# Audio tower: frames laid out by phase of the hop, contiguous stationary slices for the token products

### What is the reference?

```python
idx = jnp.arange(N)[:, None] * HOP_FRAMES + jnp.arange(PATCH_FRAMES)[None, :]
patches = mel[:, :, idx]                        # 8 frames, hop 4
x = jnp.einsum('bnp,pd->bnd', patches, W) + b   # p = 80 * 8 = 640, d = 256
h = x_hat * gamma + beta                        # after a layer norm
# h = h + attention(layernorm(h)): 16 heads, p = softplus(scores) ** 2, causal, p / sum(p)
# h = h + ffn(layernorm(h)): 8 experts, top 2, a capacity for each expert
```

### Which lines change?

The host lays the frames out by phase of the hop: 4 phases x 80 mels = 320 rows, with the columns counting hops. The rows are cut into two chunks of 128 and one of 64; the chunk of 64 stands twice, on partitions 0 to 63 and 64 to 127. A token needs the columns j and j + 1, so a stationary slice is 124 neighbouring columns. `xa` holds the high parts of the chunks 0 and 1, `xb` their low parts; in chunk 2 the lower copy holds the high part and the upper copy the low part, so that one product takes both. A tile has 17 products instead of 16: one for the bias, and for each of two shifts three for each full chunk and two for the mixed chunk. The copies that stacked 40 rows in each buffer are gone, the frames of a pair come by one DMA instead of four, and the two bias vectors have rows of their own, made on VectorE.

```diff
-            xa = sb("xa", [P, XCOLS], F32R)
-            xb = sb("xb", [P, XCOLS], F32R)
+            xa = sb("xa", [P, CHUNKS, XC], F32R)
+            xb = sb("xb", [P, 2, XC], F32R)
...
-            def patches(t, k, f):
-
-                rows = STACK + 1 if f == 0 else STACK
-                at = MID + f - HOP if k == 1 and f >= HOP else HOP * T * k + f
-                return t[:rows, at:at + HOP * (T - 1) + 1:HOP]
+            def patches(t, k, chunk, shift):
+
+                at = MID if k == 1 and shift else T * k + shift
+                return t[:, chunk, at:at + T]
...
-                def stack(n):
-
-                    h = STACK - MELS
-                    sp.wait_ge(xh_made, n)
-                    sp.dma_start(words(xa[MELS:STACK, :]), words(xa[0:h, :])).then_inc(x_stacked, 16)
-                    sp.dma_start(words(xb[MELS:STACK, :]), words(xa[h:MELS, :])).then_inc(x_stacked, 16)
-
-                def load_x(n2, parts):
+                def load_x(n2, src):
 
                     sp.wait_ge(xl_made, n2)
-                    for cols, src in parts:
-                        sp.dma_start(cols, src).then_inc(x_loaded, 16)
+                    sp.dma_start(xin, src).then_inc(x_loaded, 16)
...
-                    pool.tensor_tensor(xb[:MELS, cols], xraw[:MELS, cols], xa[:MELS, cols].bitcast(F32),
-                                       ALU.subtract).then_inc(xl_made, 1)
+                    if half == 0:
+                        pool.tensor_tensor(xb[:], xin[:, 0:2], xa[:, 0:2].bitcast(F32), ALU.subtract).then_inc(xl_made, 1)
+                    else:
+                        pool.tensor_tensor(xa[:, 2], xin[:, 2], xa[:, 2].bitcast(F32), ALU.subtract).then_inc(xl_made, 1)
...
-                        pool.wait_ge(mel_moved, 96)
-                        pool.wait_ge(setup_moved, 64)
                         pool.memset(words(big[:]), 0.0).then_inc(q_cleared, 1)
...
-                    act.activation(xa[:MELS, cols], xraw[:MELS, cols], ACT.Copy).then_inc(xh_made, 1)
+                    if half:
+                        act.activation(xa[:, 2], xin[:, 2], ACT.Copy, scale=lower[:, 0:1]).then_inc(xh_made, 1)
+                    else:
+                        act.activation(xa[:, 0:2], xin[:, 0:2], ACT.Copy).then_inc(xh_made, 1)
...
-                        pe.wait_ge(x_stacked, n * 32 + 32)
                         pe.wait_ge(xl_made, 2 * n + 2)
...
-                        last = products(o, [(patches(a, k, f), m[:STACK + (1 if f == 0 else 0), f, :])
-                                            for f in range(TAPS) for a, m in ((xa, mel_wa), (xb, mel_wb))])
+                        terms = [(one_rows[:, :], bias_rows[:, 0, :])]
+                        for shift in range(2):
+                            for chunk in range(2):
+                                f = shift * CHUNKS + chunk
+                                high, low = patches(xa, k, chunk, shift), patches(xb, k, chunk, shift)
+                                terms += [(high, mel_wh[:, f, :]), (low, mel_wh[:, f, :]), (high, mel_wl[:, f, :])]
+                            f = shift * CHUNKS + 2
+                            mixed = patches(xa, k, 2, shift)
+                            terms += [(mixed, mel_wh[:, f, :]), (mixed, mel_wl[:, f, :])]
+                        last = products(o, terms)
```

More of the change, by code:

```diff
@@ L52, in wait_apart, with audio_tower @@
     eng.sem_inc(passed, 1)
-def audio_tower(nc, x, tok_w, tok_b, gamma, beta, wqk_t, wv_t, wp_t, b_proj, wr_t, b_router, w_in, w_out,
+def audio_tower(nc, x, tok_w, biases, gamma, beta, wqk_t, wv_t, wp_t, wr_t, b_router, w_in, w_out,
                 out, tokens_dram, table_dram):
-    B, MELS, FRAMES = x.shape
+    PAIRS, _, CHUNKS, XC = x.shape
     D = tok_w.shape[2]
[L59 to L62, removed]
+    T = 124
+    N = (XC - T - 1) // 2
+    B = 2 * PAIRS
     NP = 2 * N
-    T = 124
     TILES = NP // T
@@ L80, in audio_tower @@
     SCALE = HS ** -0.5
[L81 to L88, removed]
+    XCOLS = CHUNKS * XC
+    KMIX = P // 2
+    MID = 2 * N + 1
+    assert CHUNKS == 3 and TILES == 3 and N - T == T // 2 and XC == MID + T
     UNITS = 12
@@ L145, in audio_tower @@
             token_id = sb("token_id", [P, TILES])
-            mel_wa = sb("mel_wa", [P, TAPS, D], F32R)
-            mel_wb = sb("mel_wb", [P, TAPS, D], F32R)
-            bias_raw = sb("bias_raw", [1, 2, D])
+            mel_wh = sb("mel_wh", [P, 2 * CHUNKS, D], F32R)
+            mel_wl = sb("mel_wl", [P, 2 * CHUNKS, D], F32R)
+            bias_raw = sb("bias_raw", [P, 2, D])
+            bias_rows = sb("bias_rows", [P, 2, D], F32R)
+            lower = sb("lower", [P, 1])
             qk_wh = sb("qk_wh", [P, CT, 2 * D], F32R)
@@ L154, in audio_tower @@
             p_wl = sb("p_wl", [P, 4, D], F32R)
-            p_bias = sb("p_bias", [P, D], F32R)
             one_rows = sb("one_rows", [P, T], F32R)
@@ L184, in audio_tower @@
             probs = [probs_all[:, i, :] for i in range(RING)]
[L186 to L192, removed]
+            stage = probs_all[:].rearrange("p r q -> p (r q)")
+            xin = xraw[:, 0:XCOLS].rearrange("p (t c) -> p t c", t=CHUNKS)
             u = sb("u", [P, 4, NP])
@@ L239, in audio_tower @@
             pool_setup = sem("pool_setup")
-            mel_moved = sem("mel_moved")
-            setup_moved = sem("setup_moved")
             x_loaded = sem("x_loaded")
@@ L245, in audio_tower @@
             xl_made = sem("xl_made")
-            x_stacked = sem("x_stacked")
             tok_done = sem("tok_done")
@@ L354, in unit @@
                 return w // 6, w // 3 % 2, w % 3
-            def patches(t, k, f):
-                rows = STACK + 1 if f == 0 else STACK
-                at = MID + f - HOP if k == 1 and f >= HOP else HOP * T * k + f
-                return t[:rows, at:at + HOP * (T - 1) + 1:HOP]
+            def patches(t, k, chunk, shift):
+                at = MID if k == 1 and shift else T * k + shift
+                return t[:, chunk, at:at + T]
             def frames(n):
[L364 to L371, removed]
+                return x[n] if isinstance(n, int) else x[bass.ds(n, 1)].rearrange("a p t c -> (a p) t c")
             block = mem.enter_context(nc.Block())
@@ L376, in _ @@
             def _(sp):
[L378 to L381, removed]
-                    sp.dma_start(cols, src).then_inc(x_loaded, 16)
-                sp.wait_ge(own, 3)
-                sp.dma_start(words(xa[STACK:STACK + 1, :]), words(one_line)).then_inc(mel_moved, 16)
-                sp.dma_start(words(xb[STACK:STACK + 1, :]), words(one_line)).then_inc(mel_moved, 16)
+                sp.dma_start(stage[:, 0:2 * CHUNKS * D].rearrange("p (f d) -> p f d", f=2 * CHUNKS),
+                             tok_w).then_inc(patch_w_loaded, 16)
+                for row in (0, 32):
+                    sp.dma_start(bias_raw[row:row + 1], biases).then_inc(patch_w_loaded, 16)
+                sp.dma_start(xin, frames(0)).then_inc(x_loaded, 16)
                 sp.dma_start(wr[:], wr_t.rearrange("(c p) e -> p c e", p=P)).then_inc(w_loaded, 16)
@@ L389, in _ @@
                 sp.dma_start(bet[:], beta.partition_broadcast(P)).then_inc(w_loaded, 16)
[L390 to L394, removed]
                 def later_setup():
[L398 to L401, removed]
                     sp.wait_ge(w_stage_free, 1)
@@ L488, in body @@
                         move_rden(i - 1)
-                    if here(i + 2):
-                        stack(count(2 * i + 6))
                     if isinstance(i, int) and i == -2:
+                        sp.wait_ge(dve_setup, 2)
                         sp.dma_start(stage[:, 0:CT * 2 * D].rearrange("p (c n) -> p c n", c=CT),
@@ L546, in x_lo @@
                     need(pool, tok_done, 2 * n)
-                    cols = slice(half * (XCOLS // 2), (half + 1) * (XCOLS // 2))
-                    pool.tensor_tensor(xb[:MELS, cols], xraw[:MELS, cols], xa[:MELS, cols].bitcast(F32),
-                                       ALU.subtract).then_inc(xl_made, 1)
+                    if half == 0:
+                        pool.tensor_tensor(xb[:], xin[:, 0:2], xa[:, 0:2].bitcast(F32), ALU.subtract).then_inc(xl_made, 1)
+                    else:
+                        pool.tensor_tensor(xa[:, 2], xin[:, 2], xa[:, 2].bitcast(F32), ALU.subtract).then_inc(xl_made, 1)
                 def affine(n, beta_too):
@@ L629, in _ @@
                 act.wait_ge(pool_setup, 11)
+                act.wait_ge(dve_setup, 2)
                 def x_hi(n, half):
                     if half == 0:
-                        act.wait_ge(x_loaded, n * 64 + 64)
+                        act.wait_ge(x_loaded, n * 16 + 16)
                         need(act, tok_done, 2 * n)
-                    cols = slice(half * (XCOLS // 2), (half + 1) * (XCOLS // 2))
-                    act.activation(xa[:MELS, cols], xraw[:MELS, cols], ACT.Copy).then_inc(xh_made, 1)
+                    if half:
```

(50 more changed lines are left out.)

### What did one profiled run look like?

One profiled execution on the slowest core, in us unless ns is written; L12 is line 12 of the kernel. 1 busy time (PEld: TensorE's weight loads), 2 busy tenths in 40 slices (PEclk: granted clock), 3 DMA queues, 4 the chain that ended last, 5 costly groups with the idle time before them and its releaser, 6 DMA issues. The chain is left out here.

```text
span 1535.0 us, 24170 instructions
## 1 busy us (share of the span) xinstructions
PE 1237.4 (81%) x8256; PEld 1063.6 (69%) x8256; DVE 889.8 (58%) x2137; ACT 688.1 (45%) x1250; POOL 658.9 (43%) x564
## 2 busy tenths in 40 slices
PE   2378889788788877978798797986416999999997
PEld 2367668577576756757577585774315999999997
DVE  4554766767648676774867667674423444544442
ACT  0156555655546554564655555574302333333230
POOL 4331332543526434351643525442354545554533
PEclk9679789798887987878898897996657999999999
DMA  5111222222322222222222221211312323343422
GB/s 127 48 50 33 59 75 45 61 57 57 73 43 52 61 53 59 44 67 50 49 57 56 73 50 40 52 33 30 89 21 75 81 33 89 93 96 93 103 28 26
DMA packets 77618, 91.48 MB, mean 60 GB/s; under 512 B 27065, under 2 KB 65888, under 8 KB 77368
## 3 DMA queue, kind: packets, MB, share of 16 engines
q1 hardware_dynamic: 60120, 77.53, 19.4%
q0 software_dynamic: 17408, 12.85, 6.6%
HBM read 36.93 MB, written 20.01 MB: 37 GB/s over the span
## 5 line engine op out<-in xcount | busy, mean ns | idle before, releaser
L574 POOL TENSOR_SCALAR_AFFINE_SELECT probs_all<-probs_all 128x512 f32<-128x512 f32 (+1 forms) x192 | 131.8, 687 | 533.0 <-ACT probs_all L707 532.1
L1082 PE MATMUL score<-big,kh 128*128 128x372 f32 (+1 forms) x640 | 225.5, 440 | 114.0 <-DVE probs_all L930 99.5
L1082 PEld LDWEIGHTS score<-big,kh 128*128 128x128 f32 x640 | 128.6, 232 | 167.8 <-DVE probs_all L930 128.1
L930 DVE SCALAR_TENSOR_TENSOR probs_all<-score,probs_all 128x744 f32<-128x744 f32 (+1 forms) x192 | 158.6, 826 | 84.0 <-ACT probs_all L703 57.4
L699 ACT ACTIVATE probs_all<-score 128x744 f32<-128x744 f32 (+1 forms) x192 | 135.3, 705 | 113.5 <-PE score L1082 112.5
L1387 POOL DMA_INDIRECT out<-y,lists x64 | 116.0, 1813 | 141.6 <-DVE y L1480 131.0
L1082 PE MATMUL work<-mel_wa,xa 120*124 120x256 f32 (+1 forms) x384 | 150.6, 392 | 29.9 <-DMA xb<-xa 29.9
L920 DVE TENSOR_SCALAR probs_all<-probs_all 128x744 f32<-128x744 f32 (+1 forms) x192 | 149.8, 780 | 27.5 <-ACT probs_all L699 27.4
L703 ACT ACTIVATE probs_all<-probs_all 128x744 f32<-128x744 f32 (+1 forms) x192 | 142.0, 739 | 48.8 <-DVE probs_all L920 44.9
L589 POOL DMA_INDIRECT table<-entry,place_i x96 | 127.1, 1324 | 59.1 <-issue 33.8
L1082 PE MATMUL work<-mel_wb,xb 120*124 120x256 f32 (+1 forms) x384 | 150.9, 393 | 0.0
(11 more groups left out here) (176 smaller groups left out, 3053.3 us busy)
## 6 DMA issues: line engine op xcount, KB each, us to landing
big<-q_hl SPq DMA_DIRECT2D x256, 46.5 KB, 2.2
probs_all<-in_w_in SPq DMA_DIRECT2D x8, 1024.0 KB
xraw<-in_w_out SPq DMA_DIRECT2D x8, 1024.0 KB
h_next<-h SPq DMA_DIRECT2D x16, 372.0 KB
h_kept<-h_next SPq DMA_DIRECT2D x16, 372.0 KB
out<-h SPq DMA_DIRECT2D x16, 372.0 KB
tokens<-xn SPq DMA_DIRECT2D x16, 372.0 KB
xa<-xa SPq DMA_DIRECT2D x16, 310.6 KB
```

Of the source, the lines that this page charges most:

```text
L574: pool.affine_select(out=a, in_=a, compare_op=ALU.is_ge, fill=0.0, base=0, pattern=pattern, channel_multiplier=-1).then_inc(causal_done, 1)
L930: dve.scalar_tensor_tensor(out=a, in0=x_, scalar=SCALE, in1=a, op0=ALU.mult, op1=ALU.max).then_inc(max_done, 1)
L1082: last = pe.matmul(o, lhs, rhs, start=(t == 0), stop=(t == len(terms) - 1))
```

### What were the times without the change?

| | before |
|---|---|
| median time of 3 runs | 1539.11 us |
| the profiled execution: span | 1535.0 us |
| TensorE matmul busy, share of the span | 1237.4 us, 81% |
| VectorE busy | 889.8 us, 58% |
| ScalarE busy | 688.1 us, 45% |
| GpSimd busy | 658.9 us, 43% |
| the 16 DMA engines | 91.48 MB, mean 60 GB/s |
| first token matmul starts | 29.9 us, after idle time that a stacking copy (`xb<-xa`) ended |
| last token matmul starts | 977.9 us |
| experts' matmuls start | about 1166 us |

### Did it help?

The kernel now needs 4.0% less time.

The changed kernel takes 1476.36 us (median of 4 runs, 1474.86 to 1479.71); the kernel before, run beside it, took 1538.61 us. The ratio is 0.960, with a 95% interval of 0.9584 to 0.9616: 62 us, or 4%, less.

A forecast was written before the change was run, and what follows sets the result against it. The prediction took the strided stationary's load to pace TensorE's token block, with the other engines waiting for TensorE. It summed 1539 - 78 (block) + 15 (waits) - 6 (smaller terms) = 1470 us, range 1445 to 1500.

The forecast's parts named there:

- The block: TensorE's token products, paced by the strided stationary's load: 10.9 us a pair falls to 6.0, 78 us less in 16 pairs.
- What waits would take back: Other waits, seen in TensorE's 166 us of idle time between 160 and 1100 us, take back some 15 us.
- GpSimd's shorter split of the frames: A smaller term: GpSimd's split of the frames shrinks, but TensorE does not wait for it; no saving counted.
- The removed copies: A smaller term: the stacking copies leave the DMA engines; no size of its own given for the loop.
- The start: The first token product, which waited for the stacking copies, may come some 5 us sooner; the sum takes off 6.
- The clock, the way to the other side: Without the dense block TensorE's clock falls from 0.84 to 0.73, 620 us of other work becomes 713: 1548 us; slower 0.04.

### Why was the prediction right in its sum and wrong in its terms?

The forecast was 1470 us, 1445 to 1500, and the time came out at 1476.4 us, against 1538.6 us before. The main cause is the one it named: a stationary slice that takes every fourth column loads in 323 ns, a contiguous one in 184 ns, and the load paced the token products. The 48 products of the frames in a pair start within 5.83 us instead of 10.65 us. Where the granted clock was 0.50, strided products still came every 227 ns or so, as at 1.00, while contiguous ones came every 213 ns instead of 119: the strided pace did not follow the clock, and went with a load that took 322 to 333 ns there too. Making only that slice contiguous in the old kernel gave 1511.5 us, making it strided again in the new one 1512.9 us. The Trainium skill, page "SBUF — State Buffer", section "Door 1: The DMA port swizzle", says that the memory is read in lines of 16 bytes and that an access on a new line pays; four fp32 values fill such a line, so every column of the old slice stood on a line of its own. The longer loads agree. The same place gives 4 fp32 as the distance that can be strided for free; here a step of just 4 took 323 ns against 184, so the measurement decides. No run tried other strides.

**The block, forecast to save 78 us.** It saved 72 us over 16 pairs by the starts of the frames' products (170.5 us in all before, 98.1 us after), less than 78 us because three blocks begin at the lower clock and take 6.5 to 7.2 us, and the first takes 7.6 us; why the first does is open. Nearly right.

**What waits would take back, forecast at 15 us.** This step failed in size. In the old kernel with the contiguous slice alone, the blocks in the 15 steps from one pair's token products to the next pair's were 70 us shorter and the steps 28 us, so 42 us went back. The forecast looked for such waits in TensorE's idle time, but did not ask what the long block had been hiding. It hid two stores of 372 KB, issued just ahead of the small copies of the softmax denominators in the same DMA queue. With the short block VectorE reached its division 5 us sooner (in the pair traced 13.6 instead of 18.5 us behind the block's start), and stood still until the denominators, behind those stores, had landed: 79.0 us in 12 steps of the old kernel with the contiguous slice, 67.8 us in the changed kernel, 24.1 us before. Issuing the stores behind the small copies brought the changed kernel to 1426.4 us, 50 us less, 31 of them in the steps; the same move in the old kernel left its steps where they were and gave 14 us, all behind its last token block. So most of the 42 us lies in these stores; where the rest lies is open.

**GpSimd's shorter split of the frames, forecast to bring nothing because TensorE does not wait for it.** This step was wrong. VectorE stands still while GpSimd's split runs, and TensorE waits for VectorE. One more subtraction of 497 columns a pair on GpSimd cost the changed kernel 11 us (in the profiled run the steps from the second block on took 19 us more, and that block started 3.3 us sooner), and moving the split to VectorE saved 9 us. The Trainium skill, page "SBUF — State Buffer", section "SBUF: two separate sides", says that VectorE and GpSimd share a pair of ports, that for some kinds of VectorE instruction whichever starts first holds it whole, and that the other blocks. The trace agrees: a clamp that takes 0.38 us at its shortest took 5.00 us, through three GpSimd instructions in a row, and ended 0.3 us behind the last, the split of 2.34 us.

**The removed copies, forecast to be off the path.** Right in the loop: two copies of 40 partitions a pair put back cost 3 us.

**The start, forecast at 5 to 6 us sooner.** It was 13.6 us. The cause was also another one: the load of the q and k weights is issued at 11.2 instead of 22.9 us, half because VectorE's first splits end at 11.2 instead of 17.0 us, half because six copies ahead of it in the queue are gone, and the row of weight splits on VectorE sets the start. Delaying the first product by 5.6 us left the second block at 66.0 us; taking GpSimd's clearing out of the way of one weight cast (11.51 us down to 1.58 us) brought that block from 65.9 to 57.1 us.

**The clock, the way to the other side.** It did not happen: over the same 12 steps it went from 0.85 to 0.84. (The 1548 us forecast for it leave out the 15 us of waits; with them the sum is 1563 us.)

So the sum is 70 us less in the blocks of 15 steps, 42 us back, some 20 us less from the other parts in the steps, and 13.6 us less at the start: 61.6 us, measured 62.2 us. The split's length goes far to explain the 20 us: one subtraction put back costs 19 us from the second block on, where 21 us are to be explained, by one profiled run of each, and a kernel's executions differ by some 5 us. Two errors, too little taken back and too little given elsewhere, nearly cancelled, so that the total came out right is in part luck.

### What carries over to other kernels?

When a long block of one engine is made shorter, list what runs under it in the DMA queues, and put small copies that somebody waits for ahead of large stores that nobody waits for. An engine off the critical path is not free if it stops one that is on it: look for instructions with a maximum far above their median and see what the neighbour does in that time. At the start, follow the queue in its order, for a load that everything needs may stand behind copies that nothing needs yet.

### What did the runs show of the hardware?

- Two copies of 53 partitions, 309 KB each, issued at 15.9 us, held the first product until 43.8 us, where two of 40 partitions and 233 KB each, issued at the same time, held it until 21.6 us, and the kernel took 1624.8 against 1479.3 us. The Trainium skill, page "DMA: Bandwidth & Descriptors", section "Why a DMA increments its semaphore by 16 and not by 1", says that a copy is spread over the largest number of engines up to 16 that divides its slowest dimension, by which it would be one for 53 and ten for 40. The times agree in direction; which engines moved the data the runs do not show.
- A cast of 128x1024 on VectorE took 11.51 us beside a clearing of 10.04 us on GpSimd, and 0.69 us with its load issued later, so that it ran behind the clearing.
- Products whose stationary takes every fourth fp32 column followed each other every 227 ns or so, at a granted clock of 0.50 as at 1.00; with a contiguous stationary it was 213 ns at 0.50 and 119 ns at 1.00.
